# One token list in six passes of 495, and one ring of buffers for gelu and its product, in the expert stage of an audio block

## The diff under test

`experts` no longer goes by sequences: the 2968 tokens are one list, padded with two zero columns to 6 passes of 495. All tiles that were 371 wide become 495 wide, and a pass writes four row tiles (128, 128, 128, 111) where it wrote three (128, 128, 115). The two `g` buffers are gone: gelu writes straight into the ring of four `m` buffers, and the product with `cast` is made in place there. For that the wait for the low part of expert n - 4 moves from the product to gelu, in place of gelu's wait for the product of expert n - 2. Four small memsets on GpSimd zero the pad, and TensorE and VectorE wait for them once. The diff, without the renamings of `T` and `SEQS` in loops and operands and the code that stores the rows:

```diff
@@ -48,7 +48,14 @@
 
 
 ROUTE_AT = [0, P, T - P]
-OUT_TILES = [(0, P), (P, P), (2 * P, T - 2 * P)]
+
+
+PASSES = 6
+WIDE = -(-TOKENS // PASSES)
+PAD = PASSES * WIDE - TOKENS
+FULL_TILES = WIDE // P
+PART = WIDE - FULL_TILES * P
+OUT_TILES = [(i * P, min(P, WIDE - i * P)) for i in range(FULL_TILES + 1)]
 
 ROUNDS = -(-(EXPERTS - TOPK) // 8)
 SENTINELS = 8 * ROUNDS - (EXPERTS - TOPK)
@@ -92,12 +99,12 @@
         def keep(name, shape, dt=F32):
             return kept.enter_context(nc.sbuf_tensor(name, shape, dt))
 
-        hT = keep("hT", [P, TOKENS])
+        hT = keep("hT", [P, TOKENS + PAD])
         ident = keep("ident", [P, P])
         ones_ln = keep("ones_ln", [P, P])
-        x_hi = keep("x_hi", [P, TOKENS], F16)
-        x_lo = keep("x_lo", [P, TOKENS], F16)
-        comb = keep("comb", [P, TOKENS], F16)
+        x_hi = keep("x_hi", [P, TOKENS + PAD], F16)
+        x_lo = keep("x_lo", [P, TOKENS + PAD], F16)
+        comb = keep("comb", [P, TOKENS + PAD], F16)
 
         tower_in = kept.enter_context(nc.semaphore("tower_in"))
         experts_in = kept.enter_context(nc.semaphore("experts_in"))
@@ -1131,12 +1138,11 @@
...
-        g = [sb(f"g{i}", [P, HALVES, T]) for i in range(2)]
-        m = [sb(f"m{i}", [P, HALVES, T]) for i in range(BUFS)]
-        m_hi = [sb(f"m_hi{i}", [P, HALVES, T], F16) for i in range(BUFS)]
-        m_lo = [sb(f"m_lo{i}", [P, HALVES, T], F16) for i in range(BUFS)]
-        o_T = sb("o_T", [P, T])
-        o_rows = sb("o_rows", [P, 3, P])
+        m = [sb(f"m{i}", [P, HALVES, WIDE]) for i in range(BUFS)]
+        m_hi = [sb(f"m_hi{i}", [P, HALVES, WIDE], F16) for i in range(BUFS)]
+        m_lo = [sb(f"m_lo{i}", [P, HALVES, WIDE], F16) for i in range(BUFS)]
+        o_T = sb("o_T", [P, WIDE])
+        o_rows = sb("o_rows", [P, FULL_TILES + 1, P])
...
@@ in experts
 def tokens(buf, b):
-            return buf[:, bass.ds(b * T, T)]
+            return buf[:, bass.ds(b * WIDE, WIDE)]
@@ -1191,9 +1198,9 @@
             for h in range(HALVES):
                 pe.wait_ge(gelu_done, done(2 * (n - 2) + h))
                 w_h, w_l = (weight(w, 0, grp, j, h) for w in (w_hi, w_lo))
-                pe.matmul(up_bank[j % 2][h][:, 0:T], w_h, tokens(x_hi, b), start=True, stop=False)
-                pe.matmul(up_bank[j % 2][h][:, 0:T], w_h, tokens(x_lo, b), start=False, stop=False)
-                pe.matmul(up_bank[j % 2][h][:, 0:T], w_l, tokens(x_hi, b), start=False, stop=True).then_inc(up_ready[h], 1)
+                pe.matmul(up_bank[j % 2][h][:, 0:WIDE], w_h, tokens(x_hi, b), start=True, stop=False)
+                pe.matmul(up_bank[j % 2][h][:, 0:WIDE], w_h, tokens(x_lo, b), start=False, stop=False)
+                pe.matmul(up_bank[j % 2][h][:, 0:WIDE], w_l, tokens(x_hi, b), start=False, stop=True).then_inc(up_ready[h], 1)
 
         def down(pe, b, grp, j, last):
             n = EXPERTS * b + GROUP * grp + j
@@ -1248,10 +1255,13 @@
 
         def gelu(act, b, grp, j):
             n = EXPERTS * b + GROUP * grp + j
-            act.wait_ge(m_ready, done(n - 2))
+            if j >= BUFS:
+                wait_lo(act, GROUPS * b + grp, j - BUFS)
+            else:
+                wait_lo(act, GROUPS * b + grp - 1, j - BUFS + GROUP)
             for h in range(HALVES):
                 act.wait_ge(up_ready[h], done(n))
-                act.activation(g[j % 2][:, h, :], up_bank[j % 2][h][:, 0:T], ACT.Gelu, scale=1 / (XSCALE * WSCALE),
+                act.activation(m[j % BUFS][:, h, :], up_bank[j % 2][h][:, 0:WIDE], ACT.Gelu, scale=1 / (XSCALE * WSCALE),
                                bias=b1_T[:, bass.ds(BLOCKS * grp + HALVES * j + h, 1)]).then_inc(gelu_done, 1)
 
         def high(act, n, j):
@@ -1306,13 +1316,8 @@
             dve.wait_ge(gelu_done, done(2 * n + 1))
             if j == 0:
                 dve.wait_ge(cast_ready, done(GROUPS * b + grp))
-            dve.wait_ge(hi_ready, done(n - BUFS))
-            if j >= BUFS:
-                wait_lo(dve, GROUPS * b + grp, j - BUFS)
-            else:
-                wait_lo(dve, GROUPS * b + grp - 1, j - BUFS + GROUP)
-            dve.tensor_tensor(m[j % BUFS][:], g[j % 2][:],
-                              cast[u][:, 0:T].unsqueeze(1).broadcast_to([P, HALVES, T]), ALU.mult).then_inc(m_ready, 1)
+            dve.tensor_tensor(m[j % BUFS][:], m[j % BUFS][:],
+                              cast[u][:, 0:WIDE].unsqueeze(1).broadcast_to([P, HALVES, WIDE]), ALU.mult).then_inc(m_ready, 1)
 
         def low(eng, n, j):
             eng.wait_ge(hi_ready, done(n))
@@ gpsimd, tensor and vector
             pool.sem_inc(lo_ready["pool"], BIAS)
+            for buf in (x_hi, x_lo, comb, hT):
+                pool.memset(buf[:, TOKENS:TOKENS + PAD], 0.0).then_inc(padded, 1)
...
+            pe.wait_ge(padded, 4)
...
-            with pe.Fori(1, SEQS - 1) as b:
+            with pe.Fori(1, PASSES - 1) as b:
...
+            dve.wait_ge(padded, 4)
```

More of the change, by code:

```diff
@@ L1152, in experts @@
         sel_zeroed, sel_made, sel_ready = sem("sel_zeroed"), sem("sel_made"), sem("sel_ready")
+        padded = sem("padded")
         b2_hi_ready, b2_ready = sem("b2_hi_ready"), sem("b2_ready")
@@ L1185, in spread @@
             pe.wait_ge(m_ready, done(n - GROUP - 1))
-            pe.matmul(cast[u][:, 0:T], sel[:, bass.ds(P * grp, P)], tokens(comb, b), start=True, stop=True).then_inc(cast_ready, 1)
+            pe.matmul(cast[u][:, 0:WIDE], sel[:, bass.ds(P * grp, P)], tokens(comb, b), start=True, stop=True).then_inc(cast_ready, 1)
         def up(pe, b, grp, j):
@@ L1203, in down @@
                 w_h, w_l = (weight(w, 1, grp, j, h) for w in (w_hi, w_lo))
-                pe.matmul(y[:, 0:T], w_h, m_hi[j % BUFS][:, h, :], start=False, stop=False)
-                pe.matmul(y[:, 0:T], w_h, m_lo[j % BUFS][:, h, :], start=False, stop=False)
-                mm = pe.matmul(y[:, 0:T], w_l, m_hi[j % BUFS][:, h, :], start=False, stop=last and h == HALVES - 1)
+                pe.matmul(y[:, 0:WIDE], w_h, m_hi[j % BUFS][:, h, :], start=False, stop=False)
+                pe.matmul(y[:, 0:WIDE], w_h, m_lo[j % BUFS][:, h, :], start=False, stop=False)
+                mm = pe.matmul(y[:, 0:WIDE], w_l, m_hi[j % BUFS][:, h, :], start=False, stop=last and h == HALVES - 1)
             mm.then_inc(down_done, 1)
@@ L1211, in tensor_start @@
             pe.wait_ge(o_ready, done(b - 1))
-            pe.matmul(y[:, 0:T], b2_hi[:], tokens(comb, b), start=True, stop=False)
-            pe.matmul(y[:, 0:T], b2_lo[:], tokens(comb, b), start=False, stop=False)
+            pe.matmul(y[:, 0:WIDE], b2_hi[:], tokens(comb, b), start=True, stop=False)
+            pe.matmul(y[:, 0:WIDE], b2_lo[:], tokens(comb, b), start=False, stop=False)
         def turn_back(pe, b):
@@ L1378, in _, with store @@
             rows = out.rearrange("b t d -> (b t) d")
-            with sp.Fori(0, SEQS) as b:
+            def store(b, last_rows):
                 sp.wait_ge(rows_ready, done(b))
-                sp.dma_start(rows[bass.ds(b * T, 2 * P), :].rearrange("(n p) d -> p n d", p=P), o_rows[:, 0:2, :]
+                sp.dma_start(rows[bass.ds(b * WIDE, FULL_TILES * P), :].rearrange("(n p) d -> p n d", p=P),
+                             o_rows[:, 0:FULL_TILES, :]).then_inc(stored, 16)
+                sp.dma_start(rows[bass.ds(b * WIDE + FULL_TILES * P, last_rows), :], o_rows[0:last_rows, FULL_TILES, :]
                              ).then_inc(stored, 16)
-                sp.dma_start(rows[bass.ds(b * T + 2 * P, T - 2 * P), :], o_rows[0:T - 2 * P, 2, :]).then_inc(stored, 16)
-            sp.wait_ge(stored, 16 * STORES * SEQS + BIAS)
+            with sp.Fori(0, PASSES - 1) as b:
+                store(b, PART)
+            store(PASSES - 1, PART - PAD)
+            sp.wait_ge(stored, 16 * STORES * PASSES + BIAS)
         @block.gpsimd
@@ L1402, in _ @@
             sequence(pool, gpsimd_group, 0, first=True)
-            with pool.Fori(1, SEQS - 1) as b:
+            with pool.Fori(1, PASSES - 1) as b:
                 sequence(pool, gpsimd_group, b)
-            sequence(pool, gpsimd_group, SEQS - 1, end=True)
+            sequence(pool, gpsimd_group, PASSES - 1, end=True)
         @block.tensor
@@ L1417, in _ @@
             sequence(pe, tensor_group, 0, first=True)
-            with pe.Fori(1, SEQS - 1) as b:
+            with pe.Fori(1, PASSES - 1) as b:
                 sequence(pe, tensor_group, b, between=lambda: turn_back(pe, b - 1))
-            sequence(pe, tensor_group, SEQS - 1, end=True, between=lambda: turn_back(pe, SEQS - 2))
-            turn_back(pe, SEQS - 1)
+            sequence(pe, tensor_group, PASSES - 1, end=True, between=lambda: turn_back(pe, PASSES - 2))
+            turn_back(pe, PASSES - 1)
         @block.scalar
@@ L1427, in copy_rows @@
                 act.wait_ge(stored, 16 * STORES * b + BIAS)
-                act.copy(o_rows[:, 0:2, :], turned[:, 0:2 * P].rearrange("p (n d) -> p n d", d=P))
```

(18 more changed lines are left out.)

## The program it belongs to

```python
def _L0_ffn_ref(x, w1, b1, w2, b2, router_w, router_b):   # x: layer norm of h, (8, 371, 128)
    E, H, K = (64, 256, 42)
    logits = x @ router_w + router_b
    probs = softmax(logits)
    top_w, top_idx = top_k(probs, K)
    top_w = softmax(top_w)
    ...
    comb = zeros((N, E)).at[arange(N)[:, None], top_idx].set(top_w)
    h = gelu(einsum('td,edh->teh', xt, w1) + b1)
    y = einsum('teh,ehd->ted', h, w2) + b2
    return einsum('ted,te->td', y, comb)
h = h + _L0_ffn_ref(_layernorm(h), ...)
```

## Where the time went without the edit

| | |
|---|---|
| median of 3 runs | 1674.45 us (1673.69 to 1674.46) |
| profiled execution: its own time / its span | 1674.58 us / 1672.4 us |
| TensorE busy over the span | 1455.0 us (87%) |
| ScalarE / VectorE / GpSimd busy | 1248.6 (75%) / 1146.0 (69%) / 905.2 us (54%) |
| busy from 1180 to 1280 us: TensorE, ScalarE, VectorE, GpSimd | 100.00, 90.86, 59.27, 62.38 us |
| busy from 720 to 740 us: TensorE, ScalarE, VectorE, GpSimd | 16.11, 17.70, 18.28, 12.75 us |
| granted TensorE clock in both stretches | 1.00 of full speed |

### One profiled run, no edit

One profiled execution on the slowest core, in us unless ns is written; L12 is line 12 of the kernel. 1 busy time (PEld: TensorE's weight loads), 2 busy tenths in 40 slices (PEclk: granted clock), 3 DMA queues, 4 the chain that ended last, 5 costly groups with the idle time before them and its releaser, 6 DMA issues.

```text
span 1672.4 us, 28966 instructions
## 1 busy us (share of the span) xinstructions
PE 1455.0 (87%) x7613; PEld 851.2 (51%) x7613; DVE 1146.0 (69%) x1468; ACT 1248.6 (75%) x2171; POOL 905.2 (54%) x582
## 2 busy tenths in 40 slices
PE   7477778777776645878999999999999999999998
PEld 4234434434433323445666666666666666666665
DVE  1269999999999837998556556565655555556564
ACT  2375665665663316888999899999999999999997
POOL 0025655655655403666566666656666566666665
PEclk9669998989998857999999999999999999999999
DMA  3012221211221102332000000000000000000000
GB/s 85 0 42 56 60 48 41 59 49 41 58 50 46 42 1 90 111 102 76 6 1 1 5 0 0 5 0 0 5 0 0 5 0 0 5 0 0 6 1 5
DMA packets 39601, 46.00 MB, mean 28 GB/s; under 512 B 5892, under 2 KB 37366, under 8 KB 39542
## 3 DMA queue, kind: packets, MB, share of 16 engines
q1 hardware_dynamic: 39542, 45.30, 9.9%
HBM read 43.57 MB, written 1.71 MB: 27 GB/s over the span
## 4 chain that ended last, share of the span: by engine, by line
PE 52%; issue 5%; POOL 3%; ACT 1%; DVE 1%; DMA 0%; POOLq 0%; DVEq 0%; ACTq 0%; SPq 0%
PE y L1204 9%; PE y L1205 9%; PE y L1206 9%; PE up L1196 8%; PE up L1195 8%; PE up L1194 8%; POOL m_lo L1320 3%; PE cast L1186 1%; DMA stage<-in_L_ffn_w_dram 0%; ACT m_hi L1260 0%; DVE w_lo L1299 0%; ACT g L1254 0%; DVE m L1314 0%; PE turned L1220 0%; ACT w_hi L1291 0%
## 5 line engine op out<-in xcount | busy, mean ns | idle before, releaser
L1320 POOL TENSOR_TENSOR m_lo<-m,m_hi 128x742 f16<-128x742 f32 x384 | 632.7, 1649 | 400.0 <-ACT m_hi L1260 399.0
L1314 DVE TENSOR_TENSOR m<-g,cast 128x742 f32<-128x742 f32 x512 | 474.5, 927 | 360.2 <-ACT g L1254 348.4
L1254 ACT ACTIVATE g<-up,b_T 128x371 f32<-128x371 f32 x1024 | 534.9, 570 | 98.1 <-PE up L1196 96.8
L1260 ACT CAST m_hi<-m 128x742 f16<-128x742 f32 x512 | 411.1, 803 | 5.9 <-DVE m L1314 5.4
L1204 PE MATMUL y<-m_hi,w_hi 128*128 128x371 f16 x1024 | 331.6, 324 | 28.8 <-POOL m_lo L1320 22.8
L1194 PE MATMUL up<-x_hi,w_hi 128*128 (+1 forms) x1024 | 331.6, 324 | 0.0
L1195 PE MATMUL up<-x_lo,w_hi 128*128 (+1 forms) x1024 | 331.2, 323 | 0.0
L1196 PE MATMUL up<-x_hi,w_lo 128*128 (+1 forms) x1024 | 331.2, 323 | 0.0
L1206 PE MATMUL y<-m_hi,w_lo 128*128 128x371 f16 x1024 | 330.7, 323 | 0.0
L1205 PE MATMUL y<-m_lo,w_hi 128*128 128x371 f16 x1024 | 329.7, 322 | 0.0
L775 POOL TENSOR_TENSOR hc<-hs,cs 128x742 f32<-128x742 f32 x128 | 206.7, 1626 | 190.3 <-DVE hs L763 190.3
(11 more groups left out here) (200 smaller groups left out, 1157.3 us busy)
## 6 DMA issues: line engine op xcount, KB each, us to landing
cs<-c_rows SPq DMA_DIRECT2D x128, 185.5 KB, 3.0
stage<-in_L_ffn_w_dram SPq DMA_DIRECT2D x32, 512.0 KB, 3.8
out_dram<-o_rows SPq DMA_DIRECT2D x8, 128.0 KB
rows<-in_x_dram SPq DMA_DIRECT2D x1, 704.0 KB, 7.4
rows<-in_x_dram SPq DMA_DIRECT2D x1, 512.0 KB, 5.5
out_dram<-o_rows SPq DMA_DIRECT2D x8, 57.5 KB
wrow<-in_L_tok_W_dram SPq DMA_DIRECT2D x1, 320.0 KB, 3.3
rows<-in_x_dram SPq DMA_DIRECT2D x1, 256.0 KB, 3.5
```

Source lines behind the costliest of these rows:

```text
L1254: act.activation(g[j % 2][:, h, :], up_bank[j % 2][h][:, 0:T], ACT.Gelu, scale=1 / (XSCALE * WSCALE), bias=b1_T[:, bass.ds(BLOCKS * grp + ...
L1260: act.copy(m_hi[j % BUFS][:], m[j % BUFS][:]).then_inc(hi_ready, 1)
L1314: dve.tensor_tensor(m[j % BUFS][:], g[j % 2][:], cast[u][:, 0:T].unsqueeze(1).broadcast_to([P, HALVES, T]), ALU.mult).then_inc(m_ready, 1)
L1320: eng.tensor_tensor(m_lo[j % BUFS][:], m[j % BUFS][:], m_hi[j % BUFS][:], ALU.subtract).then_inc(lo_ready[LO_ON[j]], 1)
```

## Forecast, written ahead of the run

VectorE was taken to bound the first pass, TensorE the later ones: 642.2 + 1 start + 182 + 5 x 163.6 + 6.5 tail = 1649.7 us span, time 2.1 above: 1652 us, between 1638 and 1663.

## On the chip

New time over old: 0.9921, so faster.

The changed kernel takes 1661.53 us (median of 4 runs, 1660.11 to 1663.16) against 1674.45: ratio 0.9921, 95% interval 0.9904 to 0.9939. That is 12.9 us faster, inside the forecast range, 9.5 us above the forecast.

A forecast was written before the change was run, and what follows sets the result against it.

The forecast's parts named there:

- TensorE bounds the later passes, and only a fixed cost per matmul goes: Later expert passes: back-to-back matmuls set the length, 209.2 ns each at 495 columns, 163.6 us a pass; saving a few us.
- The shared ring costs nothing: Gelu's new wait: TensorE issues that up projection behind a down projection that already waited for the same low part; no cost.
- The larger gain is the first pass: First expert pass: grows from 161 to only 182 us while doing a third more tokens.
- VectorE sets the first pass, which grows by its 80 instructions x 0.26 us: First pass: VectorE's work fills 147 of 161 us; 64 products and 16 low parts lengthen, adding 21 us.
- The tail grows by 0.9 us: End of the kernel, after the last residual add: a longer tail, entered in the sum as 6.5 us.
- The strongest way to slower: every wait of the first pass scales with the width, 215 us: First pass 215 us, later passes' pitch up 1%, total 1693 us; slower was given 0.05.

## Afterwards

### Why the prediction was right, and 9.5 us too low

The main cause of the gain is the loading and splitting of the weights. It is done once, in the first pass, and it hides better behind a first pass with a third more tokens: the first pass took 161.0 us where a later one took 123.4, a surplus of 37.6, and now takes 190.4 where a later one takes 163.3, a surplus of 27.1. With one group's weights used for all, so that nothing else was loaded or split, the kernel at 371 columns took 1640.94 us and the one at 495 took 1638.89: the gain shrinks from 12.9 to 2.05 us. Of the 10.5 us by which the surplus fell, 6.4 are idle time of TensorE in the first pass (27.3 us before, 20.9 now) and 4.1 are busy time in excess of a later pass (10.3 and 6.2). The excess goes with the granted clock, which averaged 0.95 of full speed over the first pass before and 0.97 now; the forecast had no term for it, and no run sets the clock apart from the waits.

The forecast gain was 22 us and 12.9 came; the range held with 1.5 us to spare.

Point by point:

- *TensorE bounds the later passes, and only a fixed cost per matmul goes.* Right. A later pass was forecast at 163.6 us and took 163.3. A matmul of 495 columns was forecast at 209.2 ns in a row and cost 209.2 (3346 in 700 us of TensorE without a gap), 3.0 above 495 columns at 2.4 GHz; at 371 it was 158.1 (4427 in 700 us), 3.5 above. Eight passes at the later pace were 987.0 us and six are 979.9: 7.1 us. The Trainium skill, page "TensorE: Matmul & The Clock Gate", section "Wait — 56ns, not 53.3ns?", gives about 2.5 ns as a fixed cost per matmul at 2.4 GHz; the 3.0 and 3.5 of these traces, averages that include the ends of the passes, lie a little above it. Of the 7.1 us, 4.6 go again at start and end.
- *The shared ring costs nothing.* Nearly right. With the ring alone, at 371 columns, the kernel took 1.0012 (1.0001 to 1.0023) of its time, the first pass 161.2 us and the later ones 123.8 instead of 123.4. In the changed kernel no such cost shows, since its later passes came out below the forecast. All of the gain is the width's.
- *The larger gain is the first pass.* Right in kind, too large in size: this is the term that failed. It was forecast at 182 us and took 190.4, which is 8.4 of the 9.7 us by which the forecast span of 1649.7 missed 1659.4.
- *VectorE sets the first pass, which grows by its 80 instructions x 0.26 us.* This step failed. The products did take 1.19 us each, but VectorE's other instructions stretched (its weight splits from 56.4 to 61.0 us for the low parts alone), so that its busy time grew by 26.6 us (140.9 to 167.5) and not by 21. And VectorE is not alone: of the 190.4 us ScalarE was busy 165.6, VectorE 167.5 and TensorE 169.5. With 16 splits taken off VectorE the first pass took 186.6 us, with 14 splits taken off ScalarE 188.5, and with both 179.4; TensorE's idle time there was 20.0, 19.7 and 13.6 us, against 20.9 in the changed kernel. So each of the two engines hides most of what the other loses. Letting ScalarE make the float16 high part `m_hi` before its weight split, and not after, changed only who waits for whom: TensorE still idled 20.3 us, and the kernel took the same 0.9921 of the time before. A sum over one engine, with its old idle time added, did not give the length of a pass in which four engines wait for each other and three are busy for nearly the same time. How the last 11 us (179.4 against 168.5 without any splitting) divide between the remaining splits and the loads stays open.
- *The tail grows by 0.9 us.* It grew by 2.8: from the last add to the end 8.4 us instead of 5.6. The last pass has two pad columns, so its last store has 109 rows, and it left through one DMA engine at 18 GB/s for 3 us; made as 96 and 13 rows, it left 5.8 us from add to end. The start came 1.8 us later instead of 1; single executions do not resolve this, as the first pass of the seven other kernels of this width started between 642.0 and 645.5 us.
- *The strongest way to slower: every wait of the first pass scales with the width, 215 us.* It did not happen: TensorE's wait for GpSimd's low parts in the first pass was 21.3 us before and 19.0 after.

### What to carry to other kernels

Work that is done once and hidden behind the first of several passes is worth a look when the passes change in number: its cost is the first pass's surplus over a later one, and a larger first pass can shrink it (here from 37.6 to 27.1 us). Such a surplus is better split into idle and busy time of TensorE than read as a length alone: between two executions of one first pass the idle time differed by 0.3 us and the length by 1.4. When two engines are busy alike in such a pass, taking work off either can show almost nothing (0.9 and 1.2 us of TensorE's idle time here, 7.3 for both); take both away before calling either innocent. After a change of tile sizes look at what the last, partial tile became, also for the DMA.

### What the runs showed of the hardware

A store's number of rows decides how many DMA engines carry it: 109 rows ran at a share of 0.07 (one of 16), 115 rows at 0.31 to 0.33 (about five), and 96 with 13 rows were out in under 2 us. The Trainium skill, page "DMA: Bandwidth & Descriptors", section "Why a DMA increments its semaphore by 16 and not by 1", says that the largest number up to 16 that divides the rows is taken; that gives 1 for 109 and 5 for 115, and the trace agrees.

VectorE and GpSimd instructions take longer when they meet. The low parts of late passes, and those of the first (count, min/median/max ns):

```profile
L1325 POOL TENSOR_TENSOR m_lo<-m,m_hi x147: 2062/2068/2077, 998.5 to 1494.7; 128x990 f16<-128x990 f32 x147
L1325 DVE TENSOR_TENSOR m_lo<-m,m_hi x49: 1182/1183/1185, 1006.6 to 1497.4; 128x990 f16<-128x990 f32 x49
```

```profile
L1325 POOL TENSOR_TENSOR m_lo<-m,m_hi x42: 2064/2116/3505, 651.2 to 809.3; 128x990 f16<-128x990 f32 x42
L1325 DVE TENSOR_TENSOR m_lo<-m,m_hi x15: 1175/1182/1909, 645.2 to 813.4; 128x990 f16<-128x990 f32 x15
```

In late passes they take 2.07 and 1.18 us without spread; in the first pass up to 3.5 and 1.9 us. The timeline of the first pass shows what goes with it: a low part of a weight while GpSimd has not begun, and one that meets low parts of GpSimd (start us, duration us):

```profile
647.01 1.22 DVE L1309 SCALAR_TENSOR_TENSOR w_lo<-stage,w_hi 128x1024 f16<-128x1024 f32 x1
...
710.18 2.07 POOL L1325 TENSOR_TENSOR m_lo<-m,m_hi 128x990 f16<-128x990 f32 x1 [3.19 <-ACT m_hi L1270]
710.62 2.72 DVE L1309 SCALAR_TENSOR_TENSOR w_lo<-stage,w_hi 128x1024 f32 x1
712.70 2.57 POOL L1325 TENSOR_TENSOR m_lo<-m,m_hi 128x990 f16<-128x990 f32 x1 [0.44 <-ACT m_hi L1270]
```

In this pass VectorE's 13 low parts that met no GpSimd instruction took 1.18 us, and the 4 that met one 1.79 to 1.91. Of the low parts of weights, the 28 that met one took 1.88 to 2.72 us and the one that met none 1.22. The products, which read one tile of SBUF and a PSUM bank, took 1.16 to 1.19 us either way. The Trainium skill, page "SBUF — State Buffer", section "Who interferes with whom", says that a VectorE instruction with two SBUF inputs contends with a GpSimd instruction that reads SBUF, and that one with at most one such input does not, outside VectorE's two-port modes. The trace agrees for the low parts, which read two tiles of SBUF, and for the products. The high parts of weights read one tile and stretch too, from 0.69 us to as much as 1.55 beside GpSimd; which mode they run in, no run here shows.

Low parts of weights took 3.5 us each, instead of 1.9, where VectorE had made the high parts just before. Why, no run here shows; in the first group of the changed kernel, with GpSimd still idle, such a low part took 1.22 us directly behind its high part.
